# Gated sums of a mixture of experts by TensorE products with diagonal matrices instead of VectorE's multiply-adds

## The chip, the cores and the metric

One core of one Trainium2 chip runs the whole kernel. The metric is the time of one execution on the device in microseconds. Three executions of the kernel before gave 851.6, 851.87 and 857.46 us, so the median is 851.87 us.

## The reference

A decoder layer on 8 sequences of 256 tokens with 256 features (2048 tokens): causal self-attention with 16 heads, a residual and a normalisation; attention over a context with a mask, a residual and a normalisation; then a mixture of 8 experts (256 to 1024 to 256, ReLU between), of which each token takes the two with the largest router weights, a residual and a normalisation. The change touches only the last part:

```
g = softmax(h @ Wr); top2_w, top2_idx = top_k(g, 2); top2_w /= sum(top2_w)
hid = relu(h @ W1[e]);  expert_out = hid @ W2[e]
ffn = sum over the two chosen experts of top2_w * expert_out
x = layernorm(x + ffn)
```

## The kernel before

**Stages.** `attention` runs both attentions, one batch after the other and interleaved, and the router. Each token row is scattered to a DRAM buffer sorted by expert. `experts` (line 1394 on) is the second stage, and everything that the change moves is there. It works through `NTILE` = 24 tiles of sorted rows, 15 of 256 rows and 9 of 128. `schedule(step)` calls the step of an engine once for each tile, in order; the order on each engine is the order of the program, and semaphores tie the engines together.

**A tile's step, j.** SyncE loads the weights of tile j + 2 and j + 1 and the rows. TensorE transposes the rows (L1610), makes the hidden layer (`hidden`, L1623) in the four PSUM banks `ph`, and after it the output of the tile before (`output`, L1635) in `py`. Weights and rows are split in two float16 parts. ScalarE reads `ph` with a ReLU (L1673) and then casts the weights of later tiles (`high_w1` L1658, `high_w2` L1665). VectorE makes the low parts (L1808, L1822, L1829), evacuates the output to `yt` (L1817), and in steps 2, 3 and 4 makes small tables: `used_tiles`, `gates` and `factors`, the last of which leaves in `wk` the factor of each token and each of its two results. GpSimd scatters `yt` to the DRAM buffer `home_y` at each token's own place (L1592).

**The tail.** When the used tiles are stored, SyncE loads both results of every token back with eight DMAs of 512 KB (L1560), four groups of four token tiles (`GROUP` = 4, `NT` = 16 token tiles of 128 rows) and two results for each group, and the semaphore `gathered[s]` counts the two of group s. VectorE then does for each group, in this order: eight multiply-adds of 128x256 (L1879), first `y = yg0 * wk0 + x2`, then `y = yg1 * wk1 + y`; four `bn_stats` (L1884), four `bn_aggr` (L1888) and the sum with epsilon (L1890, `stats`); and then `finish` of the group before it (L1867 to L1870, four small operations, ending in `rstd_ready`). ScalarE does for each group a logarithm (L1700) and an exponential (L1702), and after them `normalise` of the group before, four activations of 128x256 from `y` to `y` (L1694), counted by `outs`. SyncE stores a group when `outs` has reached it (L1564). TensorE and the banks `ph` have no part in the tail.

The call `wait(engine, semaphore, value)` is a wait that is left out where the value is zero or less.

Of the kernel before, what the change touches and what calls it, by code (L numbers as in the profile page):

```python
# [14 lines left out]
P = 128  # L15
# [99 lines left out]
class Router:  # L115


    def __init__(self, nc, ctx):
        def sb(n, shape, dt):
            return ctx.enter_context(nc.sbuf_tensor(n, shape, dt))  # L120


        self.homes = sb("homes", [P, TOP, NT], I32)
        self.slot = sb("slot", [P, TOP, TT], I32)
        self.x2 = sb("x2", [P, NT, D], F32)
        self.pick = sb("pick", [P, TOP, NT, E], F32)
        self.wk = sb("wk", [P, TOP, NT], F32)
        self.run = sb("run", [P, E], F32)
        self.zeros = sb("zeros", [P, D], F32)
        self.unscale = sb("unscale", [P, E, 2], F32)  # L130
        self.scale = sb("scale", [P, E, 2], F32)
        self.expert_no = sb("expert_no", [P, E], F32)
        self.owner_f = sb("owner_f", [P, COLUMNS], F32)
        self.tile_scale = sb("tile_scale", [P, 2, COLUMNS], F32)
        self.odd = sb("odd", [P, E], F32)
        self.odd_rank = sb("odd_rank", [P, E], F32)
        self.odds = sb("odds", [P, 1], F32)

        def sem(n):
            return ctx.enter_context(nc.semaphore(n))  # L140

        self.raw1 = sb("raw1", [P, 2, KT * F], F32)
        self.xin = sb("xin", [P, 2, TILE // P, D], F32)
        self.w1_in = [sem("w1_in0"), sem("w1_in1")]
        self.x_in = [sem("x_in0"), sem("x_in1")]
        self.scattered = sem("scattered")
        self.named = sem("named")
        self.slot_ready = sem("slot_ready")
        self.home_ticks = sem("home_ticks")
        self.source_f = sb("source_f", [P, ALL_PAIRS], F32)  # L150
        self.below = sb("below", [P, E, E], F32)
        self.rows = sb("rows", [P, B * S // TILE], F32)
        self.tile_no = sb("tile_no", [P, COLUMNS], F32)
        self.tiles = sb("tiles", [P, E], F32)
        self.first = sb("first", [P, E], F32)
        self.behind = sb("behind", [P, E], F32)
        self.rest = sb("rest", [P, E], I32)
        self.owner = sb("owner", [P, COLUMNS], I32)
        self.source = sb("source", [P, COLUMNS], I32)
        self.room_i = sb("room_i", [P, E], I32)  # L160
        self.room = sb("room", [P, E], F32)

        self.home_d = nc.dram_tensor("home_y", (TOP * B * S + E * ROOM + TILE, D), F32, kind="Internal").ap()
        self.name_d = nc.dram_tensor("home_of_row", (E * ROOM + TILE, 1), I32, kind="Internal").ap()

        self.xs_d = nc.dram_tensor("sorted_x", (E * ROOM + TILE, D), F32, kind="Internal").ap()
# [125 lines left out]
def attention(nc, ctx, R, x, ctx_in, mask, w_q1, w_k1, w_v1, w_o1, gate_raw, wqT, bq, wkT, bk, wvT, bv,  # L292
# [6 lines left out]
    def sem(n):  # L299
        return ctx.enter_context(nc.semaphore(n))  # L300
# [77 lines left out]
    stage_in = sem("stage_in")  # L378
    largest_ready = sem("largest_ready")
    largest_all_ready = sem("largest_all_ready")  # L380
    scale_chain = sem("scale_chain")
    logits_read = sem("logits_read")
    gate_weights = sem("gate_weights")
    chosen_ready = sem("chosen_ready")
    places_full = sem("places_full")
    places_read = sem("places_read")
    rest_ready = sem("rest_ready")
    room_cleared = sem("room_cleared")
    owner_ready = sem("owner_ready")
    slot_ready = R.slot_ready  # L390
    names_cleared = sem("names_cleared")
    scattered = R.scattered
    logits_full = sem("logits_full")
    dve_setup = sem("dve_setup")
# [21 lines left out]
    def _(sp):  # L416
# [51 lines left out]

        def iteration(i, odd):
            if i == 1:  # L470
                sp.dma_start(R.name_d.rearrange("(p n) o -> p (n o)", p=P), unnamed[:]).then_inc(names_cleared, 16)
            if i == B:
                sp.dma_start(R.xs_d[E * ROOM:E * ROOM + TILE].rearrange("(n p) d -> p n d", p=P),
                             zeros[:].unsqueeze(1).to_broadcast((P, TILE // P, D))).then_inc(mask_written, 16)
# [28 lines left out]
            if i == B:  # L503

                sp.wait_ge(rest_ready, 1)
                for e in range(E):
                    row = sp.value_load(R.rest[0:1, e:e + 1], min_val=0, max_val=E * ROOM - P - S)
                    sp.dma_start(R.xs_d[bass.ds(row, P + S)].rearrange("(n p) d -> p n d", p=P),
                                 R.zeros[:].unsqueeze(1).to_broadcast((P, (P + S) // P, D))).then_inc(room_cleared, 16)

        schedule(iteration)

# [10 lines left out]
    def _(pool):  # L523
# [68 lines left out]
        def iteration(i, odd):  # L592
# [5 lines left out]
                pool.tensor_copy(A.res[:], A.src).then_inc(A.res_copied, 1)  # L598
            if has(i, -3):
                if i == 3:  # L600
                    pool.wait_ge(names_cleared, 16)
                for k in range(TOP):
                    for t in range(TT):
                        pool.indirect_dma_start(R.name_d, bass.IndirectOffsetOnAxis(ap=slot[:, k, t:t + 1], axis=0),
                                                R.homes[:, k, (i - 3) * TT + t:(i - 3) * TT + t + 1], None)\
                            .then_inc(R.named, 16)
# [11 lines left out]
            if has(i, -2):  # L618

                wait(pool, slot_ready, i - 1)  # L620
                if i - 2 == B - 1:
                    pool.wait_ge(room_cleared, 16 * E)
                for k in range(TOP):
                    for t in range(TT):
                        pool.indirect_dma_start(R.xs_d, bass.IndirectOffsetOnAxis(ap=slot[:, k, t:t + 1], axis=0),  # L625
                                                x2[:, (i - 2) * TT + t], None).then_inc(scattered, 16)
# [448 lines left out]
    def _(dve):  # L1075
# [222 lines left out]
        def scales():  # L1298

            dve.wait_ge(largest_all_ready, 1)  # L1300
            c = Steps(dve, scale_chain, 3, 0)
            c.link(dve.tensor_scalar(power[:], largest_all[:], LEAST, None, ALU.max))
            c.link(dve.tensor_scalar(power[:].bitcast(I32), power[:].bitcast(I32), EXPONENT, None, ALU.bitwise_and))
            scale, unscale = (t[:].rearrange("p e m -> p (e m)") for t in (R.scale, R.unscale))
            c.link(dve.reciprocal(scale, power[:]))
            c.done()
            dve.tensor_scalar(unscale, power[:], 1.0 / W_SCALE, None, ALU.mult)
            dve.tensor_scalar(scale, scale, W_SCALE, None, ALU.mult)

# [82 lines left out]
def experts(nc, ctx, R, w_1, w_2, out):  # L1392
# [6 lines left out]

    XT = TILE // P  # L1400
    SPREAD = 6
    GROUP = 4
    identf = sb("ident2", [P, P], F32)
    tile_no, first, behind, owner, source, rest = R.tile_no, R.first, R.behind, R.owner, R.source, R.rest
# [28 lines left out]
    yt = sb("yt", [P, 2, XT, D], F32)  # L1433
    yg = sb("yg", [P, NT, TOP, D], F32)
    y = sb("y", [P, NT, D], F32)
    st = sb("fst", [P, NT, 6], F32)
    mv = sb("fmv", [P, NT, 2], F32)
    ve = sb("fve", [P, NT], F32)
# [8 lines left out]
    tables = sem("tables")  # L1447
    tables_ready = sem("tables_ready")
    dve_chain = sem("dve_chain2")
    stores_ready = sem("stores_ready")  # L1450
    home_in = [sem("home_in0"), sem("home_in1")]
    lone_ready = sem("lone_ready")
    lone_scaled = sem("lone_scaled")
# [17 lines left out]
    root = sem("froot")  # L1471
    outs = sem("outs")
    rstd_ready = sem("rstd_ready")
    stored = sem("stored")
    block = ctx.enter_context(nc.Block())


# [19 lines left out]
    def stored_blocks(j):  # L1497

        return sum(blocks(i) for i in range(j % 2, j + 1, 2))

    @block.sync
    def _(sp):
# [46 lines left out]
            load_home(j, u)  # L1549

        schedule(step)
        sp.wait_ge(stores_ready, 1)
        for u in range(2):
            count = sp.value_load(stores[0:1, u:u + 1], min_val=16 * SPREAD, max_val=16 * stored_blocks(NTILE - 2 + u))
            sp.wait_ge(y_stored[u], count)
# [43 lines left out]
    def _(pe):  # L1599
# [47 lines left out]

        schedule(step)
        output(NTILE - 1, (NTILE - 1) % 2, (NTILE - 1) // 2)


    @block.scalar
    def _(act):
# [14 lines left out]
        def step(j, u, i):  # L1668
# [12 lines left out]
                high_w1(j + 2)  # L1681
            if j + 1 < NTILE:
                high_w2(j + 1)

        for k in range(KT):
            wait(act, w1_in[0], 16)
# [4 lines left out]
        def normalise(s):  # L1691
            act.wait_ge(rstd_ready, s + 1)
            for t in range(s * GROUP, (s + 1) * GROUP):
                last = act.activation(y[:, t], y[:, t], ACT.Identity, bias=nmr[:, t:t + 1], scale=rstd[:, t:t + 1])  # L1694
            last.then_inc(outs, 1)

        for s in range(NT // GROUP):
# [11 lines left out]
    def _(dve):  # L1709
# [47 lines left out]
        def used_tiles():  # L1757
# [17 lines left out]
            for u in range(2):  # L1775
                c.link(dve.tensor_reduce(stores_f[:, u:u + 1], used[:, bass.ds(u, (NTILE + 1 - u) // 2, step=2)],
                                         X, ALU.add))
            dve.tensor_copy(stores[:], stores_f[:]).then_inc(stores_ready, 1)

        def gates():  # L1780
            c.link(dve.tensor_tensor(gs[:], wk[:, 0], wk[:, 1], ALU.add))
# [5 lines left out]
        def factors():  # L1787
            c.link(dve.tensor_tensor(pw[:], R.pick[:], over(unscale[:].unsqueeze(1).unsqueeze(1), (P, TOP, NT, E)),
                                     ALU.mult))
            c.link(dve.tensor_reduce(factor[:], pw[:], X, ALU.add))  # L1790
            c.link(dve.tensor_tensor(wk[:], wk[:], factor[:], ALU.mult))

        def evac_x(j, u):
            dve.wait_ge(t_done, j + 1)
# [77 lines left out]

        for s in range(NT // GROUP):
            sl = slice(s * GROUP, (s + 1) * GROUP)
            dve.wait_ge(gathered[s], 16 * TOP)
            for k in range(TOP):
                for t in range(s * GROUP, (s + 1) * GROUP):
                    c.n += 1
                    dve.scalar_tensor_tensor(y[:, t], yg[:, t, k], wk[:, k, t:t + 1], (R.x2, y)[k][:, t],  # L1879
                                             ALU.mult, ALU.add).then_inc(dve_chain, 1)  # L1880
                dve.wait_ge(dve_chain, c.n)
            for t in range(s * GROUP, (s + 1) * GROUP):
                c.n += 1
                dve.bn_stats(st[:, t], y[:, t]).then_inc(dve_chain, 1)  # L1884
            dve.wait_ge(dve_chain, c.n)
            for t in range(s * GROUP, (s + 1) * GROUP):
                c.n += 1
# [42 lines left out]
```

## Time and profile before

| what | value |
|---|---|
| median of three executions | 851.87 us |
| the profiled execution's own time | 853.34 us |
| its span, first to last instruction | 851.6 us |
| mean granted TensorE clock | 0.914 of full speed |
| busy TensorE matmul / weight load | 674.1 us (79%) / 531.6 us (62%) |
| busy VectorE | 594.5 us (70%) |
| busy ScalarE | 363.1 us (43%) |
| busy GpSimd | 194.1 us (23%) |

Busy shares are averages over stages that differ, and a stage can be bound by an engine that the whole span shows as idle. The row of forty slices on the profile page shows this: TensorE is at nine tenths or more through most of the experts' tiles, and in the last slice and a half it stands at 4 and 0 tenths while VectorE stands at 8, 6 and 6. Idle time of an engine that nothing waits for costs nothing. Times in the rows below are counted in us from the start of the span.

### The profile page before, as it was taken

What the parts mean: (1) busy time and instruction counts of PE and PEld (TensorE: products, weight loads), DVE (VectorE), ACT (ScalarE), POOL (GpSimd) and SP (SyncE); (2) the same over time, 40 slices, a digit from 0 to 9 for tenths busy, and PEclk for the clock granted to TensorE, in tenths of its full rate; (3) what the DMA queues carried; (4) which work ended last, traced back from release to release, by engine and by line L of the source; (5) the groups of instructions that cost most, each with busy time, mean ns of one, the idle gap of its engine ahead of it and who ended that gap; (6) DMA issues with size and microseconds to landing.
All of it is one profiled execution on the core that took longest, in us unless ns stands there. A gap on an engine that the chain in (4) does not pass through costs nothing. (4 is left out here: it accounts for less than half of the span.)

```text
span 851.6 us, 16729 instructions
## 1 busy us (share of the span) xinstructions
PE 674.1 (79%) x6344; PEld 531.6 (62%) x6344; DVE 594.5 (70%) x1261; ACT 363.1 (43%) x624; POOL 194.1 (23%) x224
## 2 busy tenths in 40 slices
PE   4259689888888987988897877653799999999940
PEld 3136467666666765766665544352599989999930
DVE  3563666686686775875866626344899988999866
ACT  1004134444345344443443451401566665576614
POOL 2312022115223241261160230312011211211210
PEclk9578889999999999999999998866799999999975
DMA  4755875565777749747655150627978888987562
GB/s 136 87 110 138 119 114 101 109 79 125 131 125 87 126 96 143 91 109 126 77 113 107 40 75 2 135 55 188 270 250 280 297 275 272 297 284 252 184 222 99
DMA packets 105078, 126.07 MB, mean 148 GB/s; under 512 B 13864, under 2 KB 94408, under 8 KB 105000
## 3 DMA queue, kind: packets, MB, share of 16 engines
q1 hardware_dynamic: 89208, 98.12, 53.6%
q10 hardware_dynamic: 11360, 17.57, 7.0%
q0 software_dynamic: 4432, 9.33, 3.0%
q8 instruction: 50, 0.82, 0.5%
q14 instruction: 28, 0.23, 0.1%
HBM read 84.51 MB, written 14.91 MB: 117 GB/s over the span
## 5 line engine op out<-in xcount | busy, mean ns | idle before, releaser
L957 ACT ACTIVATE p<-ps 128x384 f32<-128x384 f32 (+1 forms) x256 | 131.8, 543 | 97.6 <-PE ps L718 50.2
L1112 DVE TENSOR_REDUCE cross_mx<-pm 128x2 f32<-128x512 f32 x128 | 84.3, 686 | 56.6 <-PE pm L682 56.5
L1623 PE MATMUL ph<-xTt,w 128*128 128x256 f16 (+1 forms) x1152 | 111.0, 258 | 0.0
L1635 PE MATMUL py<-w,hid 128*128 128x256 f16 x936 | 105.9, 273 | 0.0
L1623 PEld LDWEIGHTS ph<-xTt,w 128*128 128x128 f16 x1152 | 97.7, 100 | 10.3
L1635 PEld LDWEIGHTS py<-w,hid 128*128 128x128 f16 x936 | 91.2, 98 | 10.4
L1115 DVE TENSOR_REDUCE self_mx<-pm 128x3 f32<-128x384 f32 x128 | 68.3, 553 | 32.8 <-PE pm L687 31.5
L1673 ACT ACTIVATE hid<-ph 128x512 f16<-128x512 f32 (+1 forms) x96 | 49.6, 517 | 82.4 <-PE ph L1623 82.4
L1592 POOL DMA_INDIRECT home_y<-yt,home x39 | 37.4, 958 | 191.5 <-DVE yt L1817 187.0
L686 PE MATMUL pm<-self_ks,self_qs 96*128 96x128 bf16 (+1 forms) x256 | 50.8, 255 | 28.1 <-DMA self_ks<-self_kp 16.5
L625 POOL DMA_INDIRECT sorted_x<-x,slot x32 | 31.5, 985 | 134.0 <-DVE slot L1261 126.7
L682 PE MATMUL pm<-cross_ks,cross_qs 99*128 99x256 bf16 x256 | 50.6, 286 | 14.2 <-DMA cross_qs<-cross_qp 8.1
L1822 DVE SCALAR_TENSOR_TENSOR w<-raw,tile_scale,w 128x2048 f16<-128x2048 f32 x23 | 54.0, 2348 | 9.2 <-ACT w L1658 9.2
L1829 DVE SCALAR_TENSOR_TENSOR w<-raw,tile_scale,w 128x2048 f16<-128x2048 f32 x24 | 56.3, 2346 | 2.1 <-ACT w L1665 2.0
L713 PE MATMUL ps<-cross_qs,cross_ks 102*128 102x256 bf16 x256 | 47.5, 281 | 12.6 <-ACT p L957 12.1
L1808 DVE SCALAR_TENSOR_TENSOR hid<-ph,hid 128x512 f16<-128x512 f32 (+1 forms) x96 | 51.2, 581 | 6.7 <-ACT hid L1673 6.6
L717 PE MATMUL ps<-self_qs,self_ks 99*128 99x256 bf16 (+1 forms) x256 | 51.1, 259 | 5.8 <-DMA self_qs<-self_npT 3.3
L686 PEld LDWEIGHTS pm<-self_ks,self_qs 96*128 96x128 bf16 x256 | 24.6, 100 | 41.8 <-DVE self_mx L1115 21.1
L687 PE MATMUL pm<-tri_qk,identb 128*128 128x128 bf16 x256 | 50.5, 226 | 0.0
L1658 ACT ACTIVATE w<-raw,tile_scale 128x2048 f16<-128x2048 f32 x23 | 45.8, 1993 | 6.5 <-DMA raw<-w 6.5
L1665 ACT ACTIVATE w<-raw,tile_scale 128x2048 f16<-128x2048 f32 x24 | 47.8, 1991 | 0.4 <-DMA raw<-w 0.4
L718 PE MATMUL ps<-tri_kq,identb 128*128 128x128 bf16 x256 | 45.1, 230 | 0.0
(297 smaller groups left out, 1212.2 us busy)
## 6 DMA issues: line engine op xcount, KB each, us to landing
raw<-w SPq DMA_DIRECT2D x48, 1024.0 KB, 6.2
raw<-w ACTq DMA_DIRECT2D x16, 1024.0 KB, 7.2
self_qs<-self_qp SPq DMA_DIRECT2D x48, 128.0 KB, 4.7
cross_ks<-cross_kp SPq DMA_DIRECT2D x48, 128.0 KB
cross_qs<-cross_qp SPq DMA_DIRECT2D x48, 128.0 KB, 4.6
self_ks<-self_kp SPq DMA_DIRECT2D x42, 128.0 KB, 7.7
yg<-home_y SPq DMA_DIRECT2D x8, 512.0 KB, 7.7
xin<-sorted_x SPq DMA_DIRECT2D x15, 256.0 KB, 6.4
```

Of the source, the lines that this page charges most:

```text
L682: last = pe.matmul(bank[:, t * S:(t + 1) * S], q[:, t * P:(t + 1) * P], k, start=True, stop=True)
L686: pe.matmul(bank[:, o:o + n], q[:, t * P:(t + 1) * P], k[:, 0:n], start=True, stop=False)
L687: last = pe.matmul(bank[:, o + n - P:o + n], identb[:], tri_qk[:], start=False, stop=True)
L717: pe.matmul(bank[:, o:o + n], k[:, t * P:(t + 1) * P], q[:, t * P:S], start=True, stop=False)
L957: act.activation(p[:, h % (2 * FOUR), 0:n], ps[:, h % 2, 0:n], ACT.Exp).then_inc(exp_done, 1)
L1112: last = dve.tensor_reduce(T.mx[:, :, h], bank.rearrange("p (t k) -> p t k", t=TT), X, ALU.max)
L1115: last = dve.tensor_reduce(T.mx[:, :, h], bank[:, 0:3 * P].rearrange("p (t k) -> p t k", t=3), X, ALU.max)
L1623: last = pe.matmul(o, w1[:, u, a, k, f * P:(f + 1) * P], xT[:, u, b, k, 0:n_rows], start=(n == k == 0), stop=(n == len(PRODUCTS) - 1 and k ...
L1635: last = pe.matmul(py[:, u, t * D:(t + 1) * D], hid[:, u, a, f, t * P:(t + 1) * P], w2[:, j % 3, b, f], start=(f == n == 0), stop=(f == FT ...
L1808: dve.scalar_tensor_tensor(hid[:, u, 1, 2 * f:2 * f + 2, rows], ph[:, f].rearrange("p (f t) -> p f t", f=2)[:, :, rows], 0.0, hid[:, u, 0, ...
L1822: dve.scalar_tensor_tensor(w1[:, j % 2, 1].rearrange("p k n -> p (k n)"), raw1[:, j % 2], scale[:, 0, column(j):column(j) + 1], w1[:, j % ...
L1829: dve.scalar_tensor_tensor(w2[:, j % 3, 1].rearrange("p k n -> p (k n)"), raw2[:, j % 2], scale[:, 1, column(j):column(j) + 1], w2[:, j % ...
```

## The change

The eight multiply-adds of a group leave VectorE. Instead ScalarE makes, during steps 6 to 21 of the tiles, two 128x128 float32 matrices for each token tile with the factors `wk` on the diagonal (`diag`, 32 activations of the identity matrix). In the tail TensorE makes for each token tile three float32 products of 128x128 by 128x256 that add up in half a bank of `ph`: the identity by `x2`, and the two diagonal matrices by the two results. The 16 token tiles share 8 half banks (`sums(t)`), so groups 2 and 3 go where groups 0 and 1 were, and TensorE waits for `outs` of the group two before. VectorE's `bn_stats` and ScalarE's `normalise` read the sums in PSUM. The rest of the diff joins semaphores: `tail_tables` for the tables' readiness, `cleared` for two counts of cleared rooms, `stored` made earlier, and the chain `setup` used for `scales`.

```diff
@@ experts
     SPREAD = 6
+    DIAGONALS = 6
     GROUP = 4
...
+    diag = sb("diag", [P, NT, TOP, P], F32)
...
+    def sums(t):
+
+        return ph[:, t // 2 % 4, t % 2 * D:(t % 2 + 1) * D]
...
         schedule(step)
-        sp.wait_ge(stores_ready, 1)
+        sp.wait_ge(tail_tables, 1)
...
         output(NTILE - 1, (NTILE - 1) % 2, (NTILE - 1) // 2)
+        pe.wait_ge(low_done, 4 * NTILE)
+        pe.wait_ge(diag_ready, TOP * NT)
+        for s in range(NT // GROUP):
+            wait(pe, outs, s - 1)
+            pe.wait_ge(gathered[s], 16 * TOP)
+            for t in range(s * GROUP, (s + 1) * GROUP):
+                pe.matmul(sums(t), identf[:], R.x2[:, t], start=True, stop=False)
+                for k in range(TOP):
+                    last = pe.matmul(sums(t), diag[:, t, k], yg[:, t, k], start=False, stop=(k == TOP - 1))
+            last.then_inc(summed, 1)
...
             if j + 1 < NTILE:
                 high_w2(j + 1)
+            if j == DIAGONALS:
+                act.wait_ge(tail_tables, 2)
+            if DIAGONALS <= j < DIAGONALS + NT:
+                t = j - DIAGONALS
+                for k in range(TOP):
+                    act.activation(diag[:, t, k], identf[:], ACT.Identity, scale=wk[:, k, t:t + 1]).then_inc(diag_ready, 1)
...
             for t in range(s * GROUP, (s + 1) * GROUP):
-                last = act.activation(y[:, t], y[:, t], ACT.Identity, bias=nmr[:, t:t + 1], scale=rstd[:, t:t + 1])
+                last = act.activation(y[:, t], sums(t), ACT.Identity, bias=nmr[:, t:t + 1], scale=rstd[:, t:t + 1])
             last.then_inc(outs, 1)
...
-            dve.tensor_copy(stores[:], stores_f[:]).then_inc(stores_ready, 1)
+            dve.tensor_copy(stores[:], stores_f[:]).then_inc(tail_tables, 1)
...
-            c.link(dve.tensor_tensor(wk[:], wk[:], factor[:], ALU.mult))
+            dve.tensor_tensor(wk[:], wk[:], factor[:], ALU.mult).then_inc(tail_tables, 1)
...
-            dve.wait_ge(gathered[s], 16 * TOP)
-            for k in range(TOP):
-                for t in range(s * GROUP, (s + 1) * GROUP):
-                    c.n += 1
-                    dve.scalar_tensor_tensor(y[:, t], yg[:, t, k], wk[:, k, t:t + 1], (R.x2, y)[k][:, t],
-                                             ALU.mult, ALU.add).then_inc(dve_chain, 1)
-                dve.wait_ge(dve_chain, c.n)
+            dve.wait_ge(summed, s + 1)
             for t in range(s * GROUP, (s + 1) * GROUP):
                 c.n += 1
-                dve.bn_stats(st[:, t], y[:, t]).then_inc(dve_chain, 1)
+                dve.bn_stats(st[:, t], sums(t)).then_inc(dve_chain, 1)
```

## Rows read from the trace of the kernel before

**Rows 1.** The timeline of the tail: start us, us, engine, line, operation, count.
```profile
815.21 7.35 SPq L1560 DMA_DIRECT2D yg<-home_y  x8
820.63 1.67 DVE L1879 SCALAR_TENSOR_TENSOR y<-yg,wk,x 128x256 f32<-128x256 f32 x4 [2.21 <-DMA yg<-home_y]
822.34 1.67 DVE L1879 SCALAR_TENSOR_TENSOR y<-yg,wk,y 128x256 f32<-128x256 f32 x4
824.05 1.41 DVE L1884 BATCH_NORM_STATS2 fst<-y 128x6 f32<-128x256 f32 x4
...
829.39 1.40 DVE L1884 BATCH_NORM_STATS2 fst<-y 128x6 f32<-128x256 f32 x4
...
832.11 2.08 ACT L1694 ACTIVATE y<-y,nmr,frstd 128x256 f32<-128x256 f32 x4 [0.23 <-DVE nmr L1870]
...
835.40 1.41 DVE L1884 BATCH_NORM_STATS2 fst<-y 128x6 f32<-128x256 f32 x4
...
844.13 4.04 ACT L1694 ACTIVATE y<-y,nmr,frstd 128x256 f32<-128x256 f32 x8 [0.22 <-DVE nmr L1870]
```

**Rows 2.** Timeline and one line's rows: float32 products, 8 records for 4 products.
```profile
117.71 3.73 PE L656 MATMUL cross_pp<-cross_wv,cross_cT 128*128 128x256 f32 x8
...
200.93 1.93 PE L656 MATMUL self_pp<-self_wv,self_xT 128*128 128x256 f32 x8
...
L656 PE MATMUL cross_pp<-cross_wv,cross_cT x16: 379/558/741, 117.7 to 174.7; 128*128 128x256 f32 x16
L656 PE MATMUL self_pp<-self_wv,self_xT x16: 379/379/415, 141.9 to 202.5; 128*128 128x256 f32 x16
```

**Rows 3.** Windows: from:to, us, busy of PE, PEld, DVE, ACT, POOL, granted clock, DMA.
```profile
117.60:121.40 3.80, 3.80 (x12) 2.88 (x11) 0.52 (x1) 0.49 (x1) 0.00 (x0) 0.50 1.17 121
200.80:202.80 2.00, 2.00 (x12) 1.45 (x9) 1.83 (x8) 0.79 (x4) 1.65 (x2) 1.00 0.30 78
...
594.40:599.40 5.00, 5.00 (x24) 3.75 (x25) 3.78 (x5) 0.60 (x1) 0.00 (x0) 0.50 1.12 75
599.50:602.60 3.10, 3.10 (x30) 2.65 (x28) 2.61 (x7) 1.20 (x2) 0.00 (x0) 1.00 0.56 102
602.70:606.20 3.50, 0.04 (x1) 0.00 (x0) 1.68 (x3) 3.43 (x3) 0.00 (x0) 1.00 1.05 389
606.40:607.90 1.50, 0.00 (x0) 0.00 (x0) 1.50 (x2) 1.11 (x2) 0.00 (x0) 0.50 1.12 397
607.90:613.00 5.10, 5.07 (x24) 3.70 (x25) 5.07 (x5) 2.24 (x2) 0.00 (x0) 0.50 0.96 335
613.20:616.40 3.20, 3.20 (x32) 2.86 (x31) 1.74 (x3) 1.44 (x3) 0.00 (x0) 1.00 1.01 336
...
817.90:821.00 3.10, 0.06 (x1) 0.00 (x0) 0.79 (x2) 0.00 (x0) 0.95 (x1) 1.00 1.09 370
821.00:822.00 1.00, 0.00 (x0) 0.00 (x0) 1.00 (x4) 0.00 (x0) 0.00 (x0) 0.66 1.05 370
```

**Rows 4.** ScalarE reading 128x256 float32 from PSUM with a bias, timeline.
```profile
149.35 0.84 ACT L940 ACTIVATE cross_qp<-cross_pp,cross_bq 128x256 bf16<-128x256 f32 x2 [2.08 <-PE cross_pp L647]
```

**Rows 5.** Groups by form: VectorE on 128x256, ScalarE's smallest and its 128x256.
```profile
L1139 DVE TENSOR_TENSOR cross_an<-cross_pp,cross_rec 128x256 f32<-128x256 f32 x16 | 6.8, 424 | 0.6
...
L1884 DVE BATCH_NORM_STATS2 fst<-y 128x6 f32<-128x256 f32 x16 | 5.6, 413 | 0.1
...
L1694 ACT ACTIVATE y<-y,nmr,frstd 128x256 f32<-128x256 f32 x16 | 8.2, 588 | 0.7 <-DVE nmr L1870 0.7
...
L1063 ACT ACTIVATE g<-lgs 128x16 f32<-128x16 f32 x8 | 1.7, 216 | 6.1 <-DVE lgs L1225 6.0
```

**Rows 6.** The experts' tiles: a window, waits from 600 to 820, timeline.
```profile
650.00:670.00 20.00, 20.00 (x201) 18.16 (x199) 19.80 (x23) 12.88 (x15) 3.83 (x4) 1.00 0.87 276
...
ACT hid L1673 <- PE ph L1623: 78.5, 89, 2.8
DVE w L1822 <- ACT w L1658: 9.2, 12, 1.2
...
686.20 0.60 ACT L1673 ACTIVATE hid<-ph 128x512 f16<-128x512 f32 x1 [2.82 <-PE ph L1623]
```

**Rows 7.** The timeline: float16 products of a tile's output.
```profile
679.01 5.40 PE L1635 MATMUL py<-w,hid 128*128 128x256 f16 x48
```

More of the change, by code:

```diff
@@ L147, in __init__ @@
         self.named = sem("named")
+        self.stored = sem("stored")
         self.slot_ready = sem("slot_ready")
@@ L380, in attention @@
     largest_all_ready = sem("largest_all_ready")
-    scale_chain = sem("scale_chain")
     logits_read = sem("logits_read")
@@ L387, in attention @@
     rest_ready = sem("rest_ready")
-    room_cleared = sem("room_cleared")
+    cleared = sem("cleared")
     owner_ready = sem("owner_ready")
     slot_ready = R.slot_ready
-    names_cleared = sem("names_cleared")
     scattered = R.scattered
@@ L470, in iteration @@
             if i == 1:
-                sp.dma_start(R.name_d.rearrange("(p n) o -> p (n o)", p=P), unnamed[:]).then_inc(names_cleared, 16)
+                sp.dma_start(R.name_d.rearrange("(p n) o -> p (n o)", p=P), unnamed[:]).then_inc(cleared, 16)
             if i == B:
@@ L508, in iteration @@
                     sp.dma_start(R.xs_d[bass.ds(row, P + S)].rearrange("(n p) d -> p n d", p=P),
-                                 R.zeros[:].unsqueeze(1).to_broadcast((P, (P + S) // P, D))).then_inc(room_cleared, 16)
+                                 R.zeros[:].unsqueeze(1).to_broadcast((P, (P + S) // P, D))).then_inc(cleared, 16)
         schedule(iteration)
@@ L600, in iteration @@
                 if i == 3:
-                    pool.wait_ge(names_cleared, 16)
+                    pool.wait_ge(cleared, 16)
                 for k in range(TOP):
@@ L621, in iteration @@
                 if i - 2 == B - 1:
-                    pool.wait_ge(room_cleared, 16 * E)
+                    pool.wait_ge(cleared, 16 * (E + 1))
                 for k in range(TOP):
@@ L1300, in scales @@
             dve.wait_ge(largest_all_ready, 1)
-            c = Steps(dve, scale_chain, 3, 0)
-            c.link(dve.tensor_scalar(power[:], largest_all[:], LEAST, None, ALU.max))
-            c.link(dve.tensor_scalar(power[:].bitcast(I32), power[:].bitcast(I32), EXPONENT, None, ALU.bitwise_and))
+            setup.link(dve.tensor_scalar(power[:], largest_all[:], LEAST, None, ALU.max))
+            setup.link(dve.tensor_scalar(power[:].bitcast(I32), power[:].bitcast(I32), EXPONENT, None, ALU.bitwise_and))
             scale, unscale = (t[:].rearrange("p e m -> p (e m)") for t in (R.scale, R.unscale))
-            c.link(dve.reciprocal(scale, power[:]))
-            c.done()
+            setup.link(dve.reciprocal(scale, power[:]))
             dve.tensor_scalar(unscale, power[:], 1.0 / W_SCALE, None, ALU.mult)
@@ L1449, in experts @@
     dve_chain = sem("dve_chain2")
-    stores_ready = sem("stores_ready")
+    tail_tables = sem("tail_tables")
+    diag_ready = sem("diag_ready")
+    summed = sem("summed")
     home_in = [sem("home_in0"), sem("home_in1")]
@@ L1473, in experts @@
     rstd_ready = sem("rstd_ready")
-    stored = sem("stored")
+    stored = R.stored
     block = ctx.enter_context(nc.Block())
```

## The prediction

> **What bounds the kernel now.** I began with the forty slices on the profile page, to see which engine has the work in the part that the diff touches, went on to the timeline of the last 37 us, and then looked up what each new operation costs where the same shape already runs. The timeline shows a tail that begins when the loads of the two results land and VectorE starts at 820.63 [rows 1]. From there VectorE works without a gap until the last `finish`, and its period from one group to the next is a fair measure of the tail: 829.39 - 824.05 = 5.34 us from the first to the second group (no `finish` in it), 835.40 - 829.39 = 6.01 us from the second to the third. Of that the eight multiply-adds take 1.67 + 1.67 and two short hops, 3.42 us (820.63 to 824.05). The last eight activations of ScalarE run from 844.13 for 4.04 us, to 848.17, and 3.4 us (the last store and its landing) close the span at 851.6. So VectorE sets the tail, and taking 3.42 us off each of four groups would be worth 13.7 us if what replaces them were free. The question is whether TensorE, idle here, is faster, and what it waits for.
>
> **A float32 product.** The trace has products of exactly the new shape, 128x128 weights by 128x256 values in float32, each with weights of its own. Every product leaves two records. At the full clock (granted 1.00, 2.4 GHz) eight records take 1.93 us, of which the last one's own length is 0.379: (1.93 - 0.38) / 7 = 0.221 us from start to start, 0.44 us for a product [rows 2, 3]. At the half clock (granted 0.50, 1.2 GHz) it is (3.73 - 0.74) / 7 = 0.427 us a record, 0.85 us a product [rows 2, 3]. A group is 4 token tiles by 3 products, 24 records: 23 x 0.221 + 0.38 = 5.5 us at full clock, 23 x 0.427 + 0.74 = 10.6 us at half. The removed work of VectorE was 3.42 us. **TensorE is slower at this than VectorE**, by 2 us a group even at its best. The weight loads ride beside the products in these same rows, and are in the price. (The Trainium skill, Perfetto Trace Analysis, section Engine Utilization, gives float32 in its low-high form half the array's output rate. Read as the price of a whole product, that would make it 2 x 0.109 = 0.22 us; by the rows that is the price of one of its two records, so the sum here goes by 0.44. I keep the other as a rival.)
>
> **The waits that come with it.** The sums have 8 half banks for 16 token tiles. Group 2 overwrites group 0, so TensorE waits for `outs` at 1, that is for `normalise(0)`. In the program's order `normalise(0)` follows `finish(0)` on VectorE, and this follows the statistics of group 1. So TensorE's third group cannot start until its second has gone through the statistics on VectorE, the four operations of `finish(0)` and four activations. The same holds for group 3 after group 2. What was a pipeline over three engines becomes for the second half a ring. Its turn is read from the rows: from the start of `bn_stats` of group 1 to the start of `normalise(0)` is 832.11 - 829.39 = 2.72 us; the four activations take 2.08 us from SBUF now [rows 1]. From PSUM with a bias two of the same size take 0.84 us, 0.47 + 0.37 [rows 4], so four take 0.47 + 3 x 0.37 = 1.58. With 0.1 for the two hops of semaphores the turn is 2.72 + 1.58 + 0.1 = 4.4 us, in which TensorE has nothing to do; nothing is queued behind its wait but the group itself, yet VectorE, ScalarE and the store all stand behind that group.
>
> `bn_stats` reading PSUM does not occur in the trace. VectorE's arithmetic on 128x256 from PSUM takes 424 ns on average, `bn_stats` from SBUF 413 [rows 5]. I take no change; between -0.1 and +0.3 us for four is possible, and four groups lie on the path.
>
> **The clock.** TensorE stops at 817.9 and at 821.3 its clock is halved (0.66 on average from 821 to 822) [rows 3]. Earlier it stopped near 602.7 and the clock was halved at about 606.3. When it then worked again from 607.9 on, the rows show the half clock up to 613.0 and the full one from 613.2, 5.2 us after the start; and likewise 594.4 to 599.5, 5.1 us [rows 3]. I use these two as the course of a restart: half clock when the turn is over, full clock again 5.1 us after the restart. A time t at half clock costs t x (1 - 0.221 / 0.427) = 0.48 t. The first group starts at 820.6, is halved at 821.3 and full at 825.7: 4.4 x 0.48 = 2.1 us lost. Groups 2 and 3 each start after 4.4 idle us, so at half clock: 5.1 x 0.48 = 2.45 us each.
>
> **The sum of the tail**, on the profiled execution's clock. Group 0 starts at 820.6, when its data are there [rows 1], and ends at 820.6 + 5.5 + 2.1 = 828.2. Group 1 follows, 24 x 0.221 = 5.3, end 833.5. Its data are there in time: four loads of 512 KB at about 370 GB/s [rows 3] are 5.7 us from 817.5 on, about 823. Turn 4.4: group 2 from 837.9 to 837.9 + 5.5 + 2.45 = 845.8. Turn 4.4: group 3 from 850.2 to 858.1. Then 2.77 us of statistics and `finish(2)`, eight activations from PSUM 0.47 + 7 x 0.37 = 3.06 us (now 4.04), to 864.0, and the 3.4 us of the end: 867.4 against 851.6, so **+15.8 us**.
>
> **The other edits.** *The 32 diagonal matrices* on ScalarE, 128x128 in float32: the nearest rows are 216 ns for 128x16 and 588 for 128x256 [rows 5], so 6.9 to 18.8 us of ScalarE's time in all, 0.4 to 1.2 us in each of 16 steps. Their cover is ScalarE's wait for TensorE: 12.88 us of 20 are busy, and of the 96 ReLUs, 89 waited for `ph`, for 78.5 us in all, 2.82 us for the first of one step [rows 6]. The matrices come right before such a wait. Where a step has none (ScalarE late already), the first ReLU is late by as much and the next ones catch up, since TensorE needs longer for a pair of hidden blocks than the ReLU takes. VectorE, busy 19.80 of 20 us there, waits for ScalarE's weight casts 12 times, 9.2 us in all; these come after the fourth ReLU, which is back on time. I take 0, from 0 to +3 us; without cover it would be the whole 6.9 to 18.8. A gain there is excluded, as nothing is taken from any engine in those steps. *The wait of ScalarE for `tail_tables` at 2* in step 6: VectorE passed `factors` in its step 4 before it could make the low parts that TensorE's hidden layer of step 6 follows from, so it is satisfied; behind it would stand the ReLUs of step 7. *SyncE's wait for `tail_tables` at 1* is the same event as before, its DMAs (eight loads, four stores) are the same in number and order. *TensorE's waits for `low_done` and for `diag_ready`* are over before 817.9, and stand behind its last matmul of the tiles. *The joined semaphores* count events of the same order: `cleared` at 16 x 9 is the old eight rooms and the names, which were awaited batches before; `setup` keeps the same waits between the same three operations. Nothing from these, and one link's hop fewer in `factors`.
>
> **How it stands to the runs.** The profiled execution took 853.34 us for a span of 851.6. With +15.8 it would be 869.1; from the median of 851.87 it is 867.7. I forecast **867.5 us**, 1.8% slower.
>
> **Rivals.**
> *A, the forecast,* clock lost and won as in the two restarts: 863 to 874 us: one of the three losses of 2.1 to 2.45 us absent and the statistics and activations a little cheaper on one side; on the other restarts longer by 1 or 2 us, each of these 0.48 us, and up to 3 for the matrices. Chance 0.68.
> *B, not slower: the product costs half.* If a float32 product with a diagonal or identity matrix took 0.22 us in the tail, a group would be 24 x 0.11 + 0.2 = 2.85 us, the f16 pace (5.40 us for 48) [rows 7]. The chain would be 820.6 + 5.7 + 4.4 + 2.85 + 4.4 + 2.85 + 2.8 + 3.1 + 3.4 = 850.1 at full clock, -1.5 us; half clock at the restarts adds up to 6, so 850 to 856 us. The decision falls here: of the 31 us from 820.6 to 851.6, 2 x 4.4 + 9.3 = 18.1 us are not products, 12.9 are left for four groups, 3.2 us a group or 0.27 us a product. Under that the tail is no longer than now. Against it stand all rows of this shape, 0.38 us for each record alone. Chance 0.08.
> *C, half clock through the whole tail,* if float32 products in bursts with waits between do not bring the full clock back: groups of 10.6 us, so 820.6 + 20.8 + 2 x (4.4 + 10.6) + 2.8 + 3.1 + 3.4 = 880.7, +29 us, 881 us from the median. For it: no stretch of the trace holds float32 products alone; in the rows of restarts float16 ones did most of the work. Against: the busy share was complete in both kinds. Between A and C lie tails of which one or two groups stay slow, 874 to 880. Chance of C and these 0.16.
> *D, full clock throughout,* if 4.4 us of waiting is too little to lose it and the first group keeps it too: A without its 7.0 us, +8.8, 860.7 us. Against: in the rests that began at 602.7 and 817.9 the clock had fallen before 4.4 us were over [rows 3]. Chance 0.08.
>
> **How the numbers follow.** A measurement of this kernel tells about 1% from no change: 843.4 to 860.4 us. Faster by over 1% has no case of its own; nothing in the sum reaches 843, and I leave 0.03 for what I have not seen. Within 1% are B and the lower half of D with shares of what I may have priced too high (the turn, the activations): 0.13. Slower: 0.84. The range, 859 to 879 us, takes in D and A and most of what lies between A and C, and leaves out B and C itself.
>
> **What would show each step.** In the profile of the changed kernel: 96 records of float32 products at the new lines, 5.5 us a group in full clock; TensorE starting within 0.2 us of 820.6; groups 0 and 1 back to back; TensorE idle near 4.4 us before groups 2 and 3, with ScalarE's `normalise` named as the releaser; granted clock 0.5 at their starts; four activations from PSUM in about 1.6 us; VectorE waiting for TensorE about 5 us a group; the transition from tiles to tail still at 818 to 821 (if later, the matrices cost). The prediction is wrong if a group takes under 3.2 us, if TensorE does not wait for `outs`, or if the tiles' stage changes by more than 3 us.

## The result and the profile after

The changed kernel takes 867.96 us in the median of four executions (867.55 to 871.72), the kernel before 852.35 (four executions, the three shown and one more beside the changed kernel). The ratio is 1.0181 with a 95% interval from 1.0142 to 1.0219: 1.8% slower, where 1.8% slower (867.5 us) was forecast. The interval lies wholly above 1, so the loss is clear of the noise. Medians and ratios here and below leave out executions that fell in the chip's slower state, one of e3's and two of the kernel before beside e9 and e10.

The profiled execution of the changed kernel is its slowest, 871.72 us, with a span of 870.0. It is therefore read in two parts. The first output of a tile is evacuated at 625.4 us instead of 623.2, and the last at 820.2 instead of 818.0:

```profile
L1817 DVE COPY yt<-py x24: 414/681/684, 623.2 to 818.0; 128x512 f32<-128x512 f32 x15, 128x256 f32<-128x256 f32 x9
...
L1839 DVE COPY yt<-py x24: 412/680/687, 625.4 to 820.2; 128x512 f32<-128x512 f32 x15, 128x256 f32<-128x256 f32 x9
```

From first to last that is 194.8 us in both kernels. The 2.2 us by which this execution is late were there before the first of these evacuations. What the change did stands behind them. I call *tail* the time from the first sum to the end of the span: 851.6 - 820.63 = 31.0 us before [rows 1] and 870.0 - 822.92 = 47.1 us after. The tail is **16.1 us** longer, and the medians differ by 15.6. The lines of the timeline that answer to [rows 1] (start us, us, engine, line, operation, count, and the idle time before with its releaser):

```profile
817.42 7.93 SPq L1566 DMA_DIRECT2D yg<-home_y  x8
...
822.92 0.89 PE L1662 MATMUL ph<-x,ident 128*128 128x256 f32 x2 [2.74 <-DMA yg<-home_y]
...
830.06 1.42 DVE L1900 BATCH_NORM_STATS2 fst<-ph 128x6 f32<-128x256 f32 x4 [9.43 <-PE ph L1664]
...
835.24 1.42 DVE L1900 BATCH_NORM_STATS2 fst<-ph 128x6 f32<-128x256 f32 x4 [3.14 <-PE ph L1664]
...
837.98 1.93 ACT L1716 ACTIVATE y<-ph,nmr,frstd 128x256 f32<-128x256 f32 x4 [0.22 <-DVE nmr L1892]
...
839.97 0.92 PE L1662 MATMUL ph<-x,ident 128*128 128x256 f32 x2 [4.76 <-ACT y L1716]
...
847.14 1.43 DVE L1900 BATCH_NORM_STATS2 fst<-ph 128x6 f32<-128x256 f32 x4 [9.19 <-PE ph L1664]
...
851.86 1.22 PE L1662 MATMUL ph<-x,ident 128*128 128x256 f32 x2 [4.76 <-ACT y L1716]
852.87 1.91 PE L1664 MATMUL ph<-yg,diag 128*128 128x256 f32 x4
...
855.43 1.91 PE L1664 MATMUL ph<-yg,diag 128*128 128x256 f32 x4
...
860.05 1.43 DVE L1900 BATCH_NORM_STATS2 fst<-ph 128x6 f32<-128x256 f32 x4 [10.21 <-PE ph L1664]
...
862.79 3.76 ACT L1716 ACTIVATE y<-ph,nmr,frstd 128x256 f32<-128x256 f32 x8 [0.22 <-DVE nmr L1892]
```

Read it by the starts of `bn_stats`, which come as soon as a group's last product is done. Group 0: 822.92 to 830.06, 7.14 us. Group 1 follows at once, 5.18 us. Then TensorE rests 4.76 us, and the releaser is ScalarE's `normalise`: the ring. Group 2: 839.97 to 847.14, 7.17 us. Another rest of 4.76. Group 3: 8.19 us. (Between the starts used here the two rests come to 4.73 and 4.72 us, 835.24 to 839.97 and 847.14 to 851.86.) The idle times ahead of `bn_stats` (9.43, 3.14, 9.19, 10.21) say that VectorE, which had no gap between its groups before, now waits for TensorE for 32.0 us in all. Of these 2.3 lie ahead of the first sum, where it waited 2.21 us for the loads before [rows 1]:

```profile
ACT flnv L1722 <- DVE fve L1906: 41.1, 4, 16.8
DVE fst L1900 <- PE ph L1664: 32.0, 4, 10.2
...
PE ph L1662 <- ACT y L1716: 9.5, 2, 4.8
```

The windows (from:to, us, busy time of TensorE's products, its weight loads, VectorE, ScalarE, GpSimd, granted clock, DMA) show what makes three of the four groups longer than 5.2 us:

```profile
823.70:826.20 2.50, 2.50 (x8) 1.96 (x7) 0.00 (x0) 0.00 (x0) 0.00 (x0) 0.50 1.08 370
...
830.00:835.00 5.00, 5.00 (x25) 4.23 (x23) 1.97 (x9) 0.41 (x2) 0.00 (x0) 1.00 0.32 104
835.30:839.90 4.60, 0.00 (x0) 0.00 (x0) 2.47 (x13) 2.33 (x6) 0.00 (x0) 1.00 0.00 0
840.00:840.80 0.80, 0.80 (x3) 0.69 (x4) 0.00 (x0) 0.00 (x0) 0.00 (x0) 0.69 0.00 0
841.00:843.50 2.50, 2.50 (x7) 1.97 (x7) 0.00 (x0) 0.00 (x0) 0.00 (x0) 0.50 0.56 193
843.70:847.00 3.30, 3.30 (x16) 2.66 (x14) 0.00 (x0) 0.00 (x0) 0.00 (x0) 1.00 0.00 0
847.20:851.00 3.80, 0.00 (x0) 0.00 (x0) 2.46 (x13) 1.54 (x5) 0.00 (x0) 0.94 0.00 0
851.20:856.60 5.40, 4.74 (x11) 3.85 (x12) 0.00 (x0) 0.60 (x2) 0.00 (x0) 0.50 0.29 97
```

(The counts in brackets take in records that overlap the edges of a window.) At full clock the 24 records of group 1 take 5.18 us, 0.216 each. At half clock the six records of a token tile take 855.43 - 852.87 = 2.56 us, 0.427 each. From the mean clocks of windows that hold one change of it, groups 0 and 2 were at half clock for 3.4 us each and group 3 for 5.5 us from its start.

### The profile page after: what moved, and what is told of

Same layout as the page of the kernel before. It is cut to its first block and busy times, and to the rows that moved or that the text cites. A ratio compares the mean times of both kernels' runs of the same rounds, so it can differ in the third digit from the quotient of the medians.

```text
span 870.0 us, 16923 instructions
## 1 busy us (share of the span) xinstructions
PE 701.5 (81%) x6440; PEld 553.5 (64%) x6440; DVE 581.0 (67%) x1229; ACT 371.9 (43%) x656; POOL 194.2 (22%) x224
```

## The experiments

The theory has three parts, and the experiments tell apart what each is worth in the tail: TensorE's 5.2 us for a group against VectorE's 3.4; the ring, two rests of 4.76 us; the half clock after a rest. The rivals are that the products alone are the loss, that the half banks hold in any order, that the slow starts have another cause, and that the matrices delay the tiles. Tails are read from each kernel's timeline as above, in one profiled execution of each, since the stages ahead shift the whole time by some us from one execution to the next. The runs e1 to e4, e5 to e8, and e9 and e10 were made on three chips, each beside the kernel before on the same chip.

| kernel | tail us | median us | ratio to before (95%) |
|---|---|---|---|
| before | 31.0 | 852.35 | 1 |
| changed | 47.1 | 867.96 | 1.0181 (1.0142 to 1.0219) |
| e1, own half banks | 32.4 | 852.47 | 1.0021 (0.9979 to 1.0064) |
| e2, finish early | 31.8 | 852.12 | 0.9986 (0.9946 to 1.0027) |
| e3, clock kept | 41.0 | 863.42 | 1.0132 (1.0090 to 1.0174) |
| e4, no identity | 39.0 | 860.66 | 1.0085 (1.0042 to 1.0128) |
| e5, matrices alone | 31.0 | 854.45 | 1.0025 (0.9996 to 1.0054) |
| e6, before, finish early | 30.2 | 853.25 | 1.0008 (0.9978 to 1.0039) |
| e7, shared | 25.6 | 850.97 | 0.9949 (0.9918 to 0.9979) |
| e8, all TensorE at its best | 29.7 | 854.43 | 1.0010 (0.9974 to 1.0047) |
| e9, shared again | 26.4 | 848.17 | 0.9935 (0.9902 to 0.9969) |
| e10, before again | 31.0 | 853.07 | 1.0001 (0.9972 to 1.0030) |

The medians of before beside them were 851.89 (e1 to e4), 853.67 (e5 to e8) and 853.13 us (e9, e10).

**e1: no reuse of half banks.**

```diff
+    extra = ctx.enter_context(nc.psum_tensor("extra", [P, 512], F32))
...
-        return ph[:, t // 2 % 4, t % 2 * D:(t % 2 + 1) * D]
+        n = t // 2
+        bank = ph[:, n] if n < 4 else py[:, n - 4] if n < 6 else pt[:] if n == 6 else extra[:]
+        return bank[:, t % 2 * D:(t % 2 + 1) * D]
...
-            wait(pe, outs, s - 1)
+            if s == 2:
+                pe.wait_ge(y_evac, NTILE)
```

> The changed kernel, but every token tile has a half bank of its own (the four banks of ph, both of py, pt and one more), so TensorE no longer waits for the normalised groups 0 and 1. Tail is counted from TensorE's first sum to the end of the span: 47.1 us in the changed kernel, 31.0 us before (there from VectorE's first sum). Theory, that the ring through VectorE and ScalarE is the larger part of the loss: four groups back to back, 7.1 + 3 x 5.2 us, then 2.7 + 3.8 + 3.4: a tail of 32.6 us, time 854 us, 1.6 over before, and no half clock but at the first group. Rival, that the price of the products alone is the loss and the rests are only time that would be spent elsewhere: the tail stays over 42 us, time 863 us or more.

Measured: a tail of 849.3 - 816.90 = 32.4 us. Timeline and a window of e1, as above:

```profile
816.90 1.19 PE L1666 MATMUL ph<-x,ident 128*128 128x256 f32 x2 [2.75 <-DMA yg<-home_y]
...
823.90 1.42 DVE L1904 BATCH_NORM_STATS2 fst<-ph 128x6 f32<-128x256 f32 x4 [9.28 <-PE ph L1668]
...
829.08 1.42 DVE L1904 BATCH_NORM_STATS2 fst<-ph 128x6 f32<-128x256 f32 x4 [3.14 <-PE ph L1668]
...
834.26 1.43 DVE L1904 BATCH_NORM_STATS2 fst<-py 128x6 f32<-128x256 f32 x4 [2.48 <-PE py L1668]
...
839.44 0.76 DVE L1904 BATCH_NORM_STATS2 fst<-pt 128x6 f32<-128x256 f32 x2 [2.47 <-PE extra L1668]
...
824.00:839.00 15.00, 15.00 (x71) 13.21 (x70) 6.94 (x35) 5.10 (x14) 0.00 (x0) 1.00 0.21 69
```

Three groups 5.18 us apart at full clock. The ring is worth 47.1 - 32.4 = 14.7 us: two rests of 4.76 and the slow starts behind them (7.17 + 8.19 - 2 x 5.18 = 5.0). The rival of the products alone is out; they are left with 1.4 us over before.

**e2: the same half banks, another order.**

```diff
             act.activation(y0[:, sl], lnv[:, sl], ACT.Exp, scale=-0.5).then_inc(root, 1)
-            if s > 0:
-                normalise(s - 1)
-        normalise(NT // GROUP - 1)
+            normalise(s)
...
-            if s > 0:
-                finish(s - 1)
-        finish(NT // GROUP - 1)
+            finish(s)
```

> The changed kernel with its 8 half banks, but finish and normalise of a group follow its own statistics instead of those of the next group. Theory, that it is the order of the program that makes the ring long: group 0 is normalised 5.3 us after its last product, just when group 1 ends, so TensorE hardly rests; groups end at 7.1, 12.3, 17.6 and 22.9 us, then 3.4 + 1.9 + 3.4: a tail of 31.6 us, time 853 us. Rival, that the scarce half banks hold it back in any order: a rest of some us stays ahead of group 2 and of group 3 and the time is 860 us or more.

Measured: a tail of 850.5 - 818.69 = 31.8 us, and a rest of 0.18 us ahead of group 2 and none ahead of group 3 (836.44), where 4.76 us of idle time stood each time:

```profile
831.15 0.70 PE L1662 MATMUL ph<-x,ident 128*128 128x256 f32 x2 [0.18 <-ACT y L1716]
...
836.44 0.59 PE L1662 MATMUL ph<-x,ident 128*128 128x256 f32 x2
...
841.82 1.42 DVE L1898 BATCH_NORM_STATS2 fst<-ph 128x6 f32<-128x256 f32 x4 [1.88 <-PE ph L1664]
```

The half banks are enough. It was the order of the program, which normalises a group only behind the next one's statistics, that turned two uses of a bank into a ring.

**e3: TensorE kept at work in its rests.**

```diff
         for s in range(NT // GROUP):
+            for _ in range((6, 0, 10, 10)[s]):
+                pe.matmul(pt[:, 0:D], identf[:], R.x2[:, 0], start=True, stop=True)
             wait(pe, outs, s - 1)
```

> The changed kernel, with float32 products of no use (6 ahead of group 0, 10 ahead of groups 2 and 3, into pt) that fill TensorE's rests. The ring stays. Theory, that the slow starts are the half clock after a rest: every group takes 5.2 to 5.5 us, the granted clock stays at 1.00, the tail is 5.4 + 5.2 + 4.75 + 5.4 + 4.75 + 5.4 + 9.9 = 40.9 us, time 862 us. Rival, that the slow starts come from something else (first reads of the matrices, the loads that still run): groups 0, 2 and 3 keep 7 to 8 us and the time stays at 868 us.

Measured: a tail of 861.4 - 820.44 = 41.0 us, 6.1 us less than the changed kernel's, at the same ring. Timeline and window:

```profile
825.92 1.42 DVE L1902 BATCH_NORM_STATS2 fst<-ph 128x6 f32<-128x256 f32 x4 [7.71 <-PE ph L1666]
...
830.90 4.48 PE L1660 MATMUL pt<-x,ident 128*128 128x256 f32 x20
...
835.83 0.70 PE L1664 MATMUL ph<-x,ident 128*128 128x256 f32 x2 [0.44 <-ACT y L1718]
...
841.31 1.42 DVE L1902 BATCH_NORM_STATS2 fst<-ph 128x6 f32<-128x256 f32 x4 [7.50 <-PE ph L1666]
...
836.00:846.00 10.00, 9.59 (x44) 8.10 (x44) 2.53 (x13) 2.34 (x6) 0.00 (x0) 1.00 0.15 52
```

The groups that start after a rest take 5.48 us (820.44 to 825.92, 835.83 to 841.31, and 846.03 to 851.52 for group 3) instead of 7.14 to 8.19. The half clock is the whole of the slow starts: 6.05 us by the groups, 6.1 by the tail. Over the whole time the medians differ by 4.5 us, but e3's executions spread from 858.37 to 869.06, so the price rests on the profiled one.

**e4: without the identity product** (the residual is left out of the result).

```diff
-                pe.matmul(sums(t), identf[:], R.x2[:, t], start=True, stop=False)
                 for k in range(TOP):
-                    last = pe.matmul(sums(t), diag[:, t, k], yg[:, t, k], start=False, stop=(k == TOP - 1))
+                    last = pe.matmul(sums(t), diag[:, t, k], yg[:, t, k], start=(k == 0), stop=(k == TOP - 1))
```

> The changed kernel without the product of the identity matrix and x2, so the residual is left out of the result: 16 records of products a group instead of 24. Theory, 0.43 us a product at full clock (two records of 0.216): the four groups are 16 products shorter, 6.9 to 7.5 us, time 860.5 us. Rival, half that price for a product: 3.5 us, time 864.5 us.

Measured: a tail of 39.0 us, 8.1 less for 16 products, 0.51 us each with a share at half clock. That is more than the 6.9 to 7.5 us expected: the groups are 1.86, 1.72, 1.78 and 2.75 us shorter, and the last of them also had a shorter time at half clock, 3.4 us instead of 5.5 (0.72 on average over the 6 us of the last window; here the clock was at 1.00 to the end of both rests). In the one group at full clock, group 1, the price stands alone: it takes 828.76 - 825.30 = 3.46 us for 8 products, 0.43 each.

```profile
825.30 1.43 DVE L1899 BATCH_NORM_STATS2 fst<-ph 128x6 f32<-128x256 f32 x4 [7.70 <-PE ph L1663]
828.76 1.43 DVE L1899 BATCH_NORM_STATS2 fst<-ph 128x6 f32<-128x256 f32 x4 [1.41 <-PE ph L1663]
...
829.00:833.40 4.40, 0.00 (x0) 0.00 (x0) 2.29 (x13) 2.32 (x6) 0.00 (x0) 1.00 0.01 3
841.00:843.60 2.60, 0.01 (x1) 0.01 (x1) 0.49 (x3) 2.29 (x6) 0.00 (x0) 1.00 0.00 0
843.00:849.00 6.00, 5.41 (x16) 4.14 (x16) 0.00 (x0) 0.54 (x2) 0.00 (x0) 0.72 0.26 87
```

**e5: the matrices alone, in the kernel before.** The activations of the diff's `DIAGONALS` part and the semaphore that they wait for; nobody reads the matrices.

> The kernel before, with the 32 diagonal matrices made by ScalarE in steps 6 to 21 and not used; VectorE still makes the sums. Theory, that they lie under ScalarE's wait for TensorE (387 ns each, 0.68 us for two): the time of before within 0.5 us, 852 us. Rival, that they delay the tiles: up to 32 x 0.34 = 11 us if none is covered, 1 to 3 us if some steps are late.

Measured: 194.8 us from the first to the last evacuation of a tile's output (624.1 to 818.9), as in every other kernel here, and a tail of 31.0. The whole time cannot decide it: the interval of its ratio, 1.0025, includes 1 but also the 1 to 3 us of the rival. The 194.8 us do, since all 32 matrices are made inside them (668.0 to 804.6). The matrices cost nothing there to 0.1 us:

```profile
L1691 ACT ACTIVATE diag<-ident,wk x32: 385/389/392, 668.0 to 804.6; 128x128 f32<-128x128 f32 x32
```

**e6: the order of e2 in the kernel before**, `finish(s - 1)` between the two rounds of multiply-adds and `normalise(s)` right behind the exponential.

> The kernel before, with finish of the group before put between the two rounds of multiply-adds and normalise right behind the exponential. It separates what the order alone is worth without TensorE. Theory: VectorE has the same work, the last eight activations become four (4.04 to 2.08 us), but the last finish now waits for its own logarithm and exponential (0.65 us more on the chain) and follows one more finish: 0.6 us less in all, 851.5 us. Rival: the full 2.0 us of the four activations, 850 us.

Measured: a tail of 850.4 - 820.17 = 30.2 us, 0.8 less than before. The order is worth 0.8 us with VectorE's sums and 47.1 - 31.8 = 15.3 with TensorE's. Of the 15.3, 14.0 lie ahead of the last group's `bn_stats` (860.05 - 822.92 = 37.1 against 841.82 - 818.69 = 23.1 in e2), where TensorE waited for the normalised groups, and 1.3 in the shorter end.

```profile
820.17 1.67 DVE L1877 SCALAR_TENSOR_TENSOR y<-yg,wk,x 128x256 f32<-128x256 f32 x4 [2.26 <-DMA yg<-home_y]
```

**e7 and e9: the sums shared.**

```diff
+    ORDER = (0, 2, 1, 3)
+    BY_PE = (1, 3)
...
-        for s in range(NT // GROUP):
-            wait(pe, outs, s - 1)
+        for s in BY_PE:
...
+        for n, s in enumerate(ORDER):
...
+            if s in BY_PE:
+                if n > 0:
+                    finish(n - 1)
+                dve.wait_ge(summed, BY_PE.index(s) + 1)
+            else:
+                dve.wait_ge(gathered[s], 16 * TOP)
...
```

Behind the last line stand the multiply-adds as before.

> The sums shared: VectorE makes groups 0 and 2 as before, TensorE groups 1 and 3 in eight half banks without reuse; groups are handled in the order 0, 2, 1, 3, with finish and normalise early. Theory, that VectorE sets the tail of before and TensorE beside it is worth its 3.4 us a group even though it takes longer for one: VectorE 3.4 + 2.0, from 5.8 on 3.4 + 0.65 + 2.0, finish by 13.1, group 1 (ready at 10) to 15.1, finish to 16.4, group 3 (ready at 15.2) to 18.4, then 1.35 + 1.9 + 3.4: a tail of 25.1 us, time 846 us, 0.7% faster than before. Rival, that TensorE's groups come late (half clock for both, 10.6 us each, ready at 13.5 and 24): tail 33 us, 854 us.

> The shared kernel a second time, unchanged. Its tail was 25.6 us against 31.0 before, 5.4 us less, but the median of its time only 2.7 us less, and in its profile the tail began 3.9 us later than before. Theory, that the late start is the spread of the stages ahead of the experts' tiles, which no edit touches: the median comes out 4 to 7 us under before, or the start of the tail lies nearer 820.6. Rival, that the shared kernel itself delays the work ahead of the tail by some 3 us in every execution: again 2 to 3 us faster and a tail that begins at 823 or later.

Measured: tails of 850.1 - 824.49 = 25.6 and 846.0 - 819.58 = 26.4 us, where 25.1 was expected of e7, and by the ratios 0.5% and 0.65% faster than before, both intervals below 1. The medians are 2.7 and 5.0 us under before; 846 us, expected of e7, it did not reach (850.97). From e7, and a last line from e9:

```profile
827.90 1.19 PE L1664 MATMUL ph<-x,ident 128*128 128x256 f32 x2 [6.18 <-DMA yg<-home_y]
...
830.90 1.67 DVE L1908 SCALAR_TENSOR_TENSOR y<-yg,wk,x 128x256 f32<-128x256 f32 x4 [0.98 <-DMA yg<-home_y]
...
834.98 1.41 DVE L1915 BATCH_NORM_STATS2 fst<-y 128x6 f32<-128x256 f32 x4
...
838.18 1.42 DVE L1915 BATCH_NORM_STATS2 fst<-ph 128x6 f32<-128x256 f32 x4
...
841.41 1.42 DVE L1915 BATCH_NORM_STATS2 fst<-ph 128x6 f32<-128x256 f32 x4
...
826.82 1.67 DVE L1908 SCALAR_TENSOR_TENSOR y<-yg,wk,x 128x256 f32<-128x256 f32 x4 [1.80 <-DMA yg<-home_y]
```

The three rows of `bn_stats` have no idle time before them: TensorE's sums lay ready, slow as they are, and VectorE again sets the tail with half of the multiply-adds gone. In the second pair of executions the tail began at 819.58, so the late start at 824.49 in e7's profile was not the shared kernel's. The rows also show what is still lost: group 2 is handled second but loaded third, and VectorE waits for its load, 0.98 us in e7 and 1.80 in e9. That is the 0.8 us between the two tails. Loading group 2 ahead of group 1 should give about 1 us or more; this is an estimate from these rows, no run shows it.

**e8: all sums by TensorE, at its best:** e1 and e2 together, with six useless products ahead of group 0.

> All sums by TensorE, with own half banks, finish and normalise early, and six useless products ahead of group 0 to keep the clock. Theory: 5.4 + 3 x 5.2 us of products, then 3.4 + 1.9 + 3.4: a tail of 29.7 us, time 851 us, within 1% of before, so the products alone are as long as VectorE's whole tail work. Rival, that freeing VectorE gains something beyond the chain: under 848 us.

Measured: a tail of 851.5 - 821.78 = 29.7 us, 1.3 less than before; over the whole time 1.0010, no difference. The rival, a gain beyond the chain, is out.

```profile
821.78 0.70 PE L1668 MATMUL ph<-x,ident 128*128 128x256 f32 x2
```

**e10: before against itself.**

> The kernel before against itself, as a measure of what this comparison can tell. Theory, the spread belongs to the program and not to an edit: a ratio within 0.4% of 1 and a start of the tail that differs from 820.6 by 1 to 4 us, with 194.8 us from the first to the last evacuation of a tile's output and a tail of 31.0 us as before. Rival: the start is at 820.6 within 0.3 us, so that the shifts seen in the other kernels are theirs.

Measured: 1.0001 (0.9972 to 1.0030), a tail of 850.3 - 819.30 = 31.0 us that begins 1.3 us earlier than in [rows 1]. The tail repeats within 0.1 us, the time ahead of it does not. Its start lay between 816.9 (e1) and 824.5 (e7) in the profiled executions, and it moves with the first evacuation of a tile's output. The longer executions of the kernel before have the lower mean granted clock: of the 31 beside e1 to e4, the ten under 851 us have 0.918 to 0.923 and the six over 857 us 0.898 to 0.907. What lowers it in some of them stays open.

**The loss added up.** From the first sum to the start of the last group's `bn_stats` the changed kernel takes 37.1 us and the kernel before 841.42 - 820.63 = 20.8. Its row:

```profile
841.42 1.41 DVE L1884 BATCH_NORM_STATS2 fst<-y 128x6 f32<-128x256 f32 x4
```

Of the 16.3 us between them the two rests are 9.45 (4.73 + 4.72) and the half clock is 6.05 (e3). What is left, 0.8 us, is the price of the products themselves: four groups at full clock are 3 x 5.48 + 5.18 = 21.6 us against 20.8. The end of the tail is 0.2 us shorter. So TensorE's 5.2 us against VectorE's 3.4 for the sums of a group hardly show in the tail. VectorE had to make sums and statistics one after the other, 5.34 to 6.01 us a group [rows 1]; with the sums on TensorE the two run side by side, and a group comes every 5.18 us.

## Why the prediction was right, and where it was off

*What bounds the tail.* Right. VectorE set it before, and with half of its sums taken off (e7) the tail shrinks; with all of them taken off it waits 32.0 us for TensorE. Its wait was forecast at about 5 us a group. It was 3.14 us for the group that follows another and 9.19 and 10.21 for the two behind a rest, since VectorE waits through the rests too.

*The float32 product.* Right: forecast 0.221 us a record and 5.3 us for a group behind another; measured 5.18, and 0.43 us a product (e4). Rival B, half the price, is out. The comparison drawn from it, TensorE slower than VectorE by 2 us a group, holds for the sums alone and is not where the loss came from: without rests and half clock the four groups cost 0.8 us more than before.

*The ring.* Right in place and cause (releaser `normalise`, e1 and e2). The turn was mis-sized: forecast 4.4 us, measured 4.76 twice. The term that failed is the four activations from PSUM, forecast at 1.58 us from a row with another output type and no scale from a table [rows 4], measured 1.93. One such activation takes 0.565 us where that row's takes 0.470; which of the two differences makes it was not tried. The eight at the end, forecast 3.06, took 3.76. Together this adds 1.4 us to the sum.

*The clock.* The mechanism holds (e3), rivals C and D are out, but the course of it was wrong in detail, and that step missed. I had the half clock set in during each rest and last 5.1 us from the restart. In the first rest the clock stayed at 1.00 to the end (835.3 to 839.9) and fell 0.3 us after group 2 had started; in the second it fell 1.3 us before group 3 did. Groups 0 and 2 were at half clock for 3.4 us each, group 3 for 5.5. The four groups were forecast at 7.6 + 5.3 + 7.95 + 7.9 = 28.75 and took 7.14 + 5.18 + 7.17 + 8.19 = 27.7, 1.1 us less. The two misses nearly cancel: +1.4 - 1.1 = +0.3, tail forecast 46.8, measured 47.1. That the total came within 0.5 us of the forecast is in part this luck.

*`bn_stats` from PSUM.* Forecast no change; four took 1.42 us against 1.41.

*The matrices.* Right: 0 us (e5), at 0.39 us each, inside the bounds of 0.22 and 0.59.

*The other edits.* Nothing in the tiles' stage moved, 194.8 us before and after. The edits of the semaphores were not tried one by one. They leave no mark on the stages ahead: the first evacuation comes at 619.4 to 627.0 us in the eight kernels with them and at 622.0 to 624.1 in the four without, with medians of 622.7 and 623.0.

## What to carry to other kernels

An idle engine is no free engine: compare its price for the same work in rows of the same shape and type (0.43 us of TensorE for a float32 product against 0.42 us of VectorE for the multiply-add it replaces, and three products replace two). But compare periods too: what counts is TensorE's 5.18 us a group against all that VectorE had to do for one, 5.34 to 6.01. The gain came from using it beside the busy engine rather than in its place (e7, e9). When a result moves to a buffer with fewer places than groups, follow who frees a place in the order of the program; a consumer written one group late costs 0.8 us in a pipeline and 15.3 in a ring (e6 against e2).

## What the runs showed of the hardware that was not expected

TensorE's granted clock stayed at 1.00 through a rest of 4.76 us and fell to 0.50 (1.2 GHz) only once the products ran again, so that the price of that rest fell on work that was already going on. A second rest of the same length in the same execution lost it 1.3 us before its end and cost more, 5.5 us at half clock against 3.4. In e4 the clock stayed at 1.00 to the end of both rests of 4.76 us. So the length of a rest alone does not tell when the clock falls or how long it stays low. ScalarE, reading 128x256 float32 from PSUM with scale and bias from tables, needs 1.93 us for four, only 0.15 less than from SBUF (2.08), while two with a bias alone and a bfloat16 result took 0.84 [rows 4].
